# Reaction one-hots laid with the chunk innermost, one slot-sum pair ahead of the weights, and type one-hots made once

**Profile.** The page is one execution under the profiler, slowest core; times in us unless marked ns, Lnnn a source line. Parts: engine busy times, 40 slices in busy tenths (PEclk is TensorE's granted clock), DMA queues, the critical chain, the costliest instruction groups (busy, mean ns, idle before and its releaser), DMA issues.

```text
span 6643.0 us, 80210 instructions
## 1 busy us (share of the span) xinstructions
PE 4141.7 (62%) x24589; PEld 2808.9 (42%) x24589; DVE 5348.2 (81%) x7868; ACT 1875.4 (28%) x3874; POOL 2826.2 (43%) x2522
## 2 busy tenths in 40 slices
PE   3522223225776777777777755568888888655554
PEld 1422222223334333333333322257877787544443
DVE  7566666674333999999999989989995999599999
ACT  1166666783111222222222221211111111111111
POOL 3777777600002555555555455546553666000000
PEclk6555555557885877877887766689997999555555
DMA  1111111010000111111111111122221222133332
GB/s 37 39 33 35 35 24 30 20 54 2 1 1 14 44 44 44 41 44 44 41 43 44 42 27 26 28 86 83 84 84 48 84 83 90 64 111 111 112 111 73
DMA packets 192174, 342.46 MB, mean 52 GB/s; under 512 B 71414, under 2 KB 116106, under 8 KB 191267
## 3 DMA queue, kind: packets, MB, share of 16 engines
q1 hardware_dynamic: 130067, 315.83, 14.2%
q0 software_dynamic: 61712, 21.50, 2.6%
HBM read 267.74 MB, written 75.91 MB: 52 GB/s over the span
## 4 chain that ended last, share of the span: by engine, by line
DVE 45%; PE 28%; issue 18%; ACT 4%; POOL 4%; DVEq 1%; DMA 1%; SPq 0%; POOLq 0%; ACTq 0%
PE ps L898 8%; DVE arena L1572 7%; PE ps L838 4%; PE ps L1033 3%; DVE arena L1698 3%; DVE arena L1836 3%; PE ps L985 3%; POOL arena L683 2%; DVE arena L1911 2%; DVE arena L1866 2%; DVE arena L1905 2%; DVE arena L1720 2%; DVE arena L1709 2%; DVE arena L1727 2%; PE ps L772 2%
## 5 line engine op out<-in xcount | busy, mean ns | idle before, releaser
L638 POOL DMA_INDIRECT arena<-h_tab,arena x808 | 886.8, 1097 | 1602.2 <-DMA h_tab<-nodes 805.2
L628 POOL DMA_INDIRECT sorted_d<-arena x808 | 852.1, 1055 | 303.1 <-issue 256.5
L898 PE MATMUL ps<-arena,ident 128*128 128x512 f32 x1616 | 894.4, 704 | 40.8 <-DVE arena L1727 40.8
L1033 PE MATMUL ps<-arena 128*128 128x128 f32 x6000 | 822.2, 297 | 56.1 <-DVE arena L1866 51.1
L1033 PEld LDWEIGHTS ps<-arena 128*128 128x128 f32 x6000 | 765.8, 208 | 71.0 <-issue 65.9
L1006 PE MATMUL ps<-arena 128*128 x6000 | 548.1, 205 | 291.4 <-issue 276.6
L1698 DVE TENSOR_TENSOR arena<-ps,arena 128x1024 f32<-128x1024 f32 (+1 forms) x504 | 577.2, 1187 | 144.6 <-PE ps L879 130.8
L1572 DVE TENSOR_TENSOR arena<-arena,ps 128x128 f32 x1500 | 428.9, 286 | 257.1 <-PE ps L810 102.6
L810 PE MATMUL ps<-arena 128*128 128x128 bf16 x1500 | 226.4, 306 | 648.9 <-DVE arena L1551 568.1
L681 POOL TENSOR_TENSOR arena<-arena 128x160 f32<-128x160 f32 x300 | 380.2, 1267 | 560.6 <-ACT arena L1281 560.6
L1006 PEld LDWEIGHTS ps<-arena 128*128 128x128 bf16 x6000 | 431.9, 105 | 422.8 <-issue 333.2
(11 more groups left out here) (379 smaller groups left out, 7463.0 us busy)
## 6 DMA issues: line engine op xcount, KB each, us to landing
arena<-rows_d SPq DMA_DIRECT2D x300, 640.0 KB, 4.0
comb_d<-arena SPq DMA_DIRECT2D x101, 384.0 KB, 2.8
feat_d<-nodes SPq DMA_DIRECT2D x101, 200.0 KB
arena<-feat_d SPq DMA_DIRECT2D x101, 200.0 KB
arena<-h_tab,arena POOLq DMA_INDIRECT x983, 2.7
sorted_d<-arena POOLq DMA_INDIRECT x808
arena<-fresh_d SPq DMA_DIRECT2D x101, 64.0 KB, 2.8
ef_d<-in_edge_attr_dram SPq DMA_DIRECT2D x1, 6445.0 KB
```

Of the source, the lines that this page charges most:

```text
L628: g.indirect_dma_start(sorted_d, bass.IndirectOffsetOnAxis(idx[:, c:c + 1], axis=0), rec[:, s, t, :], None).then_inc(S(f"scattered{t % 2}" ...
L638: g.indirect_dma_start(hsrc[:, t % 3, s, :], None, h_tab[0], bass.IndirectOffsetOnAxis(from_i[:, c:c + 1], axis=0)).then_inc(S(f"hsrc_in{t ...
L898: mm = pe.matmul(ps[:, 4, :], ident[:, :], terms[:, t % 2, slot, :], start=slot == 0, stop=slot == SLOTS - 1)
L1033: mm = pe.matmul(acc[:, bass.ds(to[c // GRP], P)], ohe[:, (n - 1) % 2, c, :], spread[:, (n - 1) % 2, c, :], start=False, stop=False, skip_ ...
```

**Old kernel.**

- median of 3 runs: 6641.4 us
- the profiled execution's own time: 6644.78 us
- its span: 6643.0 us, 80210 instructions
- VectorE (DVE) busy: 5348.2 us, 81%
- TensorE (PE) busy: 4141.7 us, 62%; weight loads (PEld) 2808.9 us, 42%
- GpSimd (POOL) busy: 2826.2 us, 43%
- ScalarE (ACT) busy: 1875.4 us, 28%
- attention, 3000 to 3500 us: DVE busy 454.33 us, PE 375.53 us, granted clock 0.80
- relation, 5200 to 5600 us: DVE busy 392.86 us, PE 349.94 us, granted clock 0.93
- reaction, 5700 to 6100 us: DVE busy 360.15 us, PE 214.14 us, granted clock 0.50

**Computes.**

```python
def layer1(feat, efeat, W_msg, b_msg, W_attn, b_attn, src, dst):      # attention
    w_m = (efeat @ W_msg + b_msg).reshape(E, in_f, -1)
    w_a = (efeat @ W_attn + b_attn).reshape(E, in_f, -1)
    e1, e2 = w_m * feat[src][:, :, None], w_a * feat[src][:, :, None]
    attn = softmax of e2 over the edges of each dst (segment max, exp, segment sum)
    return segment_sum(e1 * attn, dst).sum(axis=1)

def rgcn_conv(x, src, dst, edge_type, W, root, bias):                 # relation, two times
    for r in range(8):
        msg = msg + where(edge_type == r, x[src] @ W[r], 0)
    norm = 1 / max(number of edges of that dst and type, 1)
    return segment_sum(msg * norm, dst) + x @ root + bias

def layer3(x, edge_src, edge_dst, edge_vals):                         # reaction
    f = B + x * (1 - x / K) * (x / C - 1)
    xi, xj = x[edge_src], x[edge_dst]
    msg = edge_vals * xi * xj / (D + E_ * xi + H * xj)
    return f + segment_sum(msg, edge_src)
```

**Change tried.** Four things are changed.

- Attention: one pair of slot sums instead of two goes ahead of the weighing of slots 4 to 7; the other three pairs follow it. In the groups the weighing of the next group's first two pairs is put right behind the slot sums, ahead of the next turning.
- Relation: the one-hots of the types of all 1,500 chunks are made once, as bf16, before the first pass, instead of per unit as fp32 (twice over).
- Reaction: the one-hot by edge is stored as [lane, chunk] instead of [chunk, lane]. The lane numbers are written out once into `lanes_b`, so the comparison reads two bf16 operands whose innermost dimension is the 20 chunks, one contiguous and one repeated over the lanes. The matmul takes its stationary operand from that tile with a step of 20 elements.
- Memory: `dstT`, `ohdT`, `ohe_b` and `lanes_b` now lie over relation's one-hots, so the first load of `dstT` waits until relation's last unit is summed.

```diff
--- before.py
+++ after.py
@@ -335,27 +335,32 @@
         hid2 = lay([BLOCKS, HID])
         recs = lay([NCH, 4])
         srcT = lay([3, UCH * P], BF16)
-        dstT = lay([3, UCH * P], BF16)
         ohsT = lay([2, UCH * P], BF16)
-        ohdT = lay([2, UCH * P], BF16)
         h3 = lay([BLOCKS, 3 * CH], BF16)
         hres = lay([BLOCKS, CH])
         b48_row = lay([NCH], I32)
         b16_row = lay([NCH], I32)
         d128_row = lay([TURNS], I32)
         d48_row = lay([TURNS], I32)
+        rel_at = lay.at
         ohe = lay([2, UCH, P])
-        rel_type = lay([2, UCH, REL])
         spread = lay([2, UCH, HID])
+        rel_type = lay([NCH, REL], BF16)
         rows3 = lay([2, UCH, 3 * CH])
         got = lay([2, 2, UCH, CH])
         react = lay([2, UCH, CH])
 
+        lay_rea = Lay(rel_at)
+        dstT = lay_rea([3, UCH * P], BF16)
+        ohdT = lay_rea([2, UCH * P], BF16)
+
         def three_parts(k):
             return ps[:, 2 * k:2 * k + 2, 0:SPLIT * 3 * CH].rearrange("p h (c q o) -> p h c q o", c=SPLIT, q=3)
 
         recs_b = lay([NCH], BF16)
-        ohe_b = lay([2, UCH, P], BF16)
+        ohe_b = lay_rea([2, P, UCH], BF16)
+        lanes_b = lay_rea([P, UCH], BF16)
+        assert lay_rea.at <= rel_at + 2 * 2 * UCH * P
         msg = lay([2, UCH, 3 * CH], BF16)
 
         lay = Lay(0)
@@ -597,6 +602,8 @@
                 load_row(0, srcT, n % UNITS, n, "ohsT_made", n - 2, "srcT_in")
                 if n >= 2 * UNITS:
                     m = n - 2 * UNITS
+                    if m == 0:
+                        sp.wait_ge(S("unit_summed"), 2 * UNITS)
                     load_row(1, dstT, m, m, "ohdT_made", m - 2, "dstT_in")
             for k in range(2):
                 sp.wait_ge(S(f"comb_out{k}"), 16 * ((TILES + 1 - k) // 2))
@@ -927,14 +934,13 @@
             for t in range(TILES):
                 if t:
                     sum_slots(t - 1, 0)
-                    sum_slots(t - 1, 1)
                 weigh(t, 2)
                 weigh(t, 3)
                 if t >= 2:
                     turn_back(t - 2, 0)
                 if t:
-                    sum_slots(t - 1, 2)
-                    sum_slots(t - 1, 3)
+                    for j in range(1, 4):
+                        sum_slots(t - 1, j)
                 if t + 1 < TILES:
                     weigh(t + 1, 0)
                     weigh(t + 1, 1)
@@ -961,10 +967,10 @@
                     mm = pe.transpose(bank_b(6)[0:KS, s * P:(s + 1) * P], stack_b[:, s, :], ident_b[:, :])
                 mm.then_inc(S("group_turned"), 1)
 
-            def weigh_group(b):
+            def weigh_group(b, pairs):
                 t = TILES + b
                 pe.wait_ge(S("featB_copied"), b + 1)
-                for j in range(4):
+                for j in pairs:
                     n = 4 * t + j
                     pe.wait_ge(S("made"), n - 1)
                     for k in range(2):
@@ -987,10 +993,13 @@
 
             turn_group(0)
             turn_group(1)
+            weigh_group(0, (0, 1))
             for b in range(BLOCKS):
-                weigh_group(b)
+                weigh_group(b, (2, 3))
                 if b:
                     sum_group(b - 1)
+                if b + 1 < BLOCKS:
+                    weigh_group(b + 1, (0, 1))
                 if b + 2 < BLOCKS:
                     turn_group(b + 2)
             sum_group(BLOCKS - 1)
@@ -1067,7 +1076,7 @@
                     pe.wait_ge(S("rest_made"), 3 * u)
                     pe.wait_ge(S("ohe_made"), n + 1)
                     for c in range(UCH):
-                        mm = pe.matmul(sums3[:, bass.ds(to[c], 3 * CH)], ohe_b[:, n % 2, c, :], msg[:, (u - 1) % 2, c, :],
+                        mm = pe.matmul(sums3[:, bass.ds(to[c], 3 * CH)], ohe_b[:, n % 2, :, c], msg[:, (u - 1) % 2, c, :],
                                        start=False, stop=False, skip_group_check=True)
                     mm.then_inc(S("unit_summed"), 1)
 
@@ -1842,6 +1851,8 @@
                  .then_inc(S("ohe_made"), 1)
 
             dve.wait_ge(S("recs_in"), 16)
+            step(v.tensor_tensor(rel_type, bc(iota_f[:, 0:REL].unsqueeze(1), [P, NCH, REL]), bc(recs[:, :, 2:3], [P, NCH, REL]),
+                                 ALU.is_equal))
             for l in range(2):
                 parts_of_h(l + 1)
 
@@ -1857,14 +1868,11 @@
                     if u + 1 < UNITS:
                         src_turned(u + 1)
                     edge_rows(n, u, ohe, iota_f[:, :], recs[:, u * UCH:(u + 1) * UCH, 1:2])
-                    types = recs[:, u * UCH:(u + 1) * UCH, 2:3]
-                    step(v.tensor_tensor(rel_type[:, n % 2, :, :], bc(iota_f[:, 0:REL].unsqueeze(1), [P, UCH, REL]),
-                                         bc(types, [P, UCH, REL]), ALU.is_equal))
                     for half in range(2):
                         cols = slice(half * SPLIT, (half + 1) * SPLIT)
                         dve.wait_ge(S("rows_summed"), 2 * n + half + 1)
                         v.tensor_tensor(spread[:, n % 2, cols, :].rearrange("p c (r k) -> p c r k", r=REL),
-                                        bc(rel_type[:, n % 2, cols, :].unsqueeze(3), [P, SPLIT, REL, CH]),
+                                        bc(rel_type[:, u * UCH + half * SPLIT:u * UCH + (half + 1) * SPLIT, :].unsqueeze(3), [P, SPLIT, REL, CH]),
                                         bc(got[:, n % 2, 0, cols, :].unsqueeze(2), [P, SPLIT, REL, CH]),
                                         ALU.mult).then_inc(S("spread_made"), 1)
                 dve.wait_ge(S("unit_summed"), (l + 1) * UNITS)
@@ -1893,6 +1901,7 @@
                 turned_rows(u, u, ohdT, dstT, "dstT_in", "ohdT_made")
 
             step(v.tensor_copy(recs_b, recs[:, :, 0]))
+            step(v.tensor_copy(lanes_b, bc(iota_f[:, :].unsqueeze(2), [P, P, UCH])))
             both_turned(0)
             both_turned(1)
             t0, t1 = (react[:, k, :, :] for k in range(2))
@@ -1915,7 +1924,9 @@
                 part = [msg[:, u % 2, :, k * CH:(k + 1) * CH] for k in range(3)]
                 dve.wait_ge(S("part_rounded"), 2 * u + 1)
                 done(v.tensor_tensor(t1, t1, part[0], ALU.subtract), "rest_made", 3 * u + 2)
-                edge_rows(n, u, ohe_b, iota_b[:, :], recs_b[:, u * UCH:(u + 1) * UCH].unsqueeze(2))
+                dve.wait_ge(S("unit_summed"), n - 1)
+                v.tensor_tensor(ohe_b[:, n % 2, :, :], lanes_b, bc(recs_b[:, u * UCH:(u + 1) * UCH].unsqueeze(1), [P, P, UCH]),
+                                ALU.is_equal).then_inc(S("ohe_made"), 1)
                 dve.wait_ge(S("part_rounded"), 2 * u + 2)
                 done(v.tensor_tensor(part[2], t1, part[1], ALU.subtract), "rest_made", 3 * u + 3)
             step(v.tensor_scalar(ys, hs, -1.0 / 5.0, 1.0, ALU.mult, ALU.add))
```

**Estimate beforehand.** The prediction took VectorE to set the pace in all three stages, with TensorE close behind in the last two. It summed 6641 - 120 (attention) - 48 (relation) - 40 (reaction) to about 6430 us, range 6345 to 6535 us.

**Effect.** The kernel now needs 3.3% less time.

The kernel takes 6425.25 us, the median of 4 runs (6423.53 to 6430.97), against 6642.0 us for the kernel before beside it: a ratio of 0.9674, 95% interval 0.9661 to 0.9687, or 217 us less. The profiled execution has a span of 6424.9 us against 6643.0 us.

The account below looks back on a forecast made before the run.

Parts of the forecast that it names:

- the attention term: Attention's 101 tiles: VectorE's products no longer wait 130.8 us for weights behind four slot sums on TensorE; about -120 us.
- The terms of relation and of reaction: Relation: about -48 us from type one-hots leaving VectorE; reaction: -43 us from a faster one-hot, less 3 us for lanes.
- The one-hot of reaction, forecast at half: Reaction, VectorE: contiguous bf16 inputs halve the 2825 ns comparison, saving 1.4 us in a unit of 11.9 us, at most 107 us.
- Reaction, forecast -43 us: Reaction: only 0.5 to 0.6 us a unit of VectorE's saving is seen, because TensorE's own loop takes 11.35 us.
- The cap: Reaction: TensorE's loop of 11.35 us a unit, including about 2.2 us for 20 registers, limits the gain seen.
- writing out the lanes: Reaction: a one-time cost of 3 us, set against the stage's -43 us.
- the later load of the target rows: Ahead of reaction: hidden by the 60 us of dense work between the stages, so no cost.
- Relation, forecast -60 us + 12 us: Relation: 0.4 us gained for each of 150 units, limited by TensorE's little slack; one added operation costs about 12 us.
- The strongest way to slower, a dearer weight load: Reaction: the 40-byte step raises 20 weight loads from 0.1 to 0.3 us each, +260 us, kernel about 6735 us; slower 0.04.

**Why the prediction was right in the total, and where two of its terms were wrong.**

The forecast was 6430 us and the time is 6425 us. The direction and the attention term were right. The terms of relation and of reaction missed by about 44 and 58 us in opposite directions, and that the total came out within 5 us is luck: the two misses cancel.

The main cause of the measured outcome is two pieces of VectorE's time, taken from stages that VectorE paced. In attention it waited 1.26 us in each tile for two weighings (the matmuls that make what the third product reads) that stood behind two pairs of slot sums in fp32 on TensorE. With one pair of sums moved behind them the wait fell from 130.8 to 16.6 us and the tiles by 116.7 us; with that pair put back alone, and all else as changed, the kernel took 6540.7 us and the wait was 131.2 us. In reaction the one-hot fell from 2825 to 1493 ns in each of 75 units, and the stage fell by the same 99.9 us; with the old layout put back alone the kernel took 6526.05 us and the operation 2825 ns.

**Attention, forecast -120 us: right.** The weights of the third product now come 0.23 us late in the tiles looked at (16.6 us in 62 waits over the whole stage), and TensorE does the three other pairs in time that it had free: in the tile at 3000 us it stood idle for 3.92 us before the change until VectorE's differences came, and 2.07 us after it.

**The one-hot of reaction, forecast at half: right.** It takes 0.53 of its time. The Trainium skill, VectorE: DVE Perf Modes, in its perf-mode tier table, gives a bf16 `tensor_tensor` in SBUF twice the rate of an fp32 one, and its section on what auto-detection checks asks for 16-bit tensors with steps of 1. The traces agree: both versions are all bf16, and only the one whose edge row is not repeated in the innermost dimension runs at 1.7 elements a nanosecond instead of 0.9. That the repeat is the part of the layout that counts is argued from the page and was not tried alone.

**Reaction, forecast -43 us, measured -99.9 us: the term was mis-sized.** The forecast let only part of the one-hot's saving be seen, since TensorE's own work for a unit was put at 11.35 us. That sum is the step that failed: it counted 2.2 us for loading the 20 address registers ahead of the adding matmuls, in proportion to the 2.76 us seen with 25. With VectorE's reciprocal (2.15 us a unit) left out, so that VectorE is out of the way, the idle time there is 1.2 us and a unit takes 10.18 us. The loop is thus below VectorE's 10.54 us, and all that VectorE saved was seen. The trace of before couldn't show the 1.2 us, since the 2.72 us of idle time at that place was ended by VectorE. The cap does exist: of the 2.15 us of a reciprocal taken away, only 0.35 us a unit came through. Two smaller terms held: writing out the lanes took 1.5 us, and the later load of the target rows costs nothing that shows, as the stretch ahead of reaction grew by only 1.2 us.

**Relation, forecast -60 us + 12 us, measured -16.3 us + 12.7 us: the gain was too high, for a reason that was not in the sum.** The forecast took the 98.1 us of types out of VectorE's time and allowed 0.4 us a unit of it, because TensorE waited that long for VectorE. The step that failed is that nothing but TensorE would keep VectorE's saving from being seen: GpSimd's adds were not in the sum. TensorE's room was larger than the wait: with GpSimd's second add left out its loop ran at 7.43 us a unit, against 8.0 us before the change. About half of that difference was the wait; the rest was TensorE's busy time, 6.75 us a unit instead of 7.02 us, at a granted clock of 0.96 instead of 0.93 (4400 to 4840 us). But VectorE shares the stage with GpSimd, and each holds the other up. An add that starts while an operation of VectorE runs ends about 0.4 us after it (2.99 us beside a one-hot, 0.54 us in a gap), and an operation of VectorE that starts with an add under way takes about 0.3 us longer. The small operation on types had given the add time. Without it the spread waited 54.6 us more and took 32.1 us more, while the one-hot took 9.8 us less. With the types put back alone, these times returned and the kernel took 6431.27 us, so the whole relation part is worth about 4 to 6 us, hardly more than the runs scatter. With half of TensorE's adding matmuls left out, which took 0.9 us a unit off its busy time, the passes shortened by only 16.7 us together; with one of GpSimd's two adds left out, by 71 us. It is VectorE and GpSimd together that hold relation. The Trainium skill, SBUF — State Buffer, under who interferes with whom, says that a VectorE instruction with two SBUF inputs contends with a GpSimd instruction that reads SBUF. The traces agree, and show it on both sides: the one-hot takes 2825 ns with one add and 3032 ns with two.

**The strongest way to slower, a dearer weight load: present, but small.** The load went from 104 to 146 ns, not to 300 ns. It adds 0.84 us of load time to a unit, of which the run of 20 matmuls shows little (2.64 us before, 2.68 to 2.86 us after), in a stretch where TensorE waits anyway. The Trainium skill, SBUF — State Buffer, in its note on cachelines, says that an access which crosses to a new 16-byte line pays a penalty. With a step of 40 bytes every element crosses to a new line, and here the step costs 42 ns for 128 columns at a granted clock of 0.50 (1.2 GHz); with the old layout put back alone the load took 104 ns again.

**What to carry to other kernels.**

When an operation leaves the engine that paces a stage, look first at which engine works in its shadow. In this kernel VectorE's time came through in full where GpSimd was idle (reaction) and hardly at all where GpSimd used the gaps (relation). A cap read from another engine's idle time is only good if that idle time was ended by the work that is counted; where it was ended by a wait, it is an upper bound for the cost and no measure of it. A cost scaled down from another place in the loop, as the 2.2 us from 2.76 us, is a guess until a run shows it. And put the matmuls that the pacing engine waits for ahead of sums that nobody needs yet.

**What the runs showed of the hardware that was not expected.**

- Leaving out an add on GpSimd made VectorE's own comparison of 2560 fp32 elements shorter, from 3032 to 2825 ns on average, and the spread from 1706 to 1521 ns. The two engines wait for each other by whole instructions: in relation each of 195 adds that started inside a VectorE operation ended 0.37 to 0.42 us after it, whether that operation took 0.9 or 3.1 us.
- With half of relation's adding matmuls left out the granted clock fell from 0.93 to 0.69, the matmuls left took 396 ns instead of 295 ns, and TensorE's busy time fell only from 6.95 to 6.02 us a unit.
- A stationary bf16 operand with a step of 40 bytes loads in 146 ns instead of 104 ns at a granted clock of 0.50.
- Writing out the lanes, fp32 in and bf16 out with the input repeated inside, took 1494 ns for 2560 elements, about half of the 3 us that were allowed for it. So an input repeated inside did not hold this one-input operation to the 0.9 elements a nanosecond of the comparison.
- Why 20 register loads show 1.2 us of idle time where 25 show 2.1 to 2.8 us stays open; that part of them runs while the 40 gathers drain is argued and was not tried.
